# Second layer's cross attention: VectorE's other work spread between the maxima, part of it on Pool, values in quarters

## The chip, the core and the metric

The kernel is a two-layer decoder that runs as one program on one core of a Trainium2 chip. The engines are named as the profile names them: PE is TensorE (PEld its weight loads), DVE is VectorE, ACT is ScalarE, POOL is GpSimd, SP issues the transfers. The metric is the device time of one execution in microseconds. Timestamps in the rows are microseconds from the start of the span.

## The reference

Six blocks follow one another, each with a residual and a layer norm. The change touches the fifth, the cross attention of the second layer, for B = 4 batches of 512 queries and 1024 keys of the context, model width 256, 16 heads of 64:

```
xn = layernorm(x) * ln_gamma + ln_beta
q = xn @ w_q ;  k, v = split(context @ w_kv)
attn = softmax(q * 64**-0.5 @ k.T) ;  out = (attn @ v) @ w_out + b_out
x = layernorm(x + out * tanh(gate))
```

## The kernel before

The cross attention is `l1_cross_attention`. It goes over 32 pairs of heads: pair q has b, p = divmod(q, 8), so eight pairs make one batch. Every engine has its own instruction list, written out by hand in a loop over the pairs and, in each pair, over four stages s = 0 to 3. Engines wait for each other by counting semaphores only, and each takes its own list strictly in the order written.

The products are made of a high and a low part (the suffixes HI and LO): ACT rounds a tensor to its high part, DVE subtracts to get the low part, and PE multiplies high by low, low by high and high by high. So for each pair two ahead (q + 2) ACT makes the high part of the weights (`high_w`, L2603), DVE the low part (`low_w`, L2725), PE projects queries and keys (`project_q`, `project_k`), and ACT and DVE split these in turn (`high_q`, `high_k`, `low_q`, `low_k`).

The softmax subtracts a row maximum that comes from a rough product of the high parts. For the next pair (q + 1) PE makes eight rough products u = 0 to 7 (`rough`, L2924), each into banks 4 and 5. DVE reduces each to `half_max` (`half_maxima`, L2745), and after every second one takes the extreme of the two halves into `nm` (`maxima`). The next rough product waits for the half maxima of the one before, because there is only this pair of banks. The list ROUGH says in which stage they stand: 0 | 1, 2 | 3, 4 | 5, 6, 7. The first of a stage stands before the scores and the next one behind them (in stage 0 the only one stands behind). PE turns `nm` (`turn_maxima`) after stage 2 and in stage 3.

In each stage PE also does the scores of two key tiles of pair q (`scores`), ACT their exponentials (`exps`, into a ring of six tiles E), PE the weighted sum of the stage before (`weighted`, bank 6). Pool adds the exponentials up (`add`, L2553), seven additions of 128x1024 a pair. In stage 1 PE turns the sums of the pair before into denominators (bank 7), ACT keeps them (`keep_den`, L2657), DVE takes four reciprocals of 128 columns (`reciprocals`), and `normalise` (L2762) multiplies the pair's weighted sum by them into oT.

Around this lies work that comes once a batch. Values: V is made by `values` (L2916) on PE in units of six matmuls of 512 columns, kept by ACT (`keep_v`, L2626); one half of V (8 units) in p = 0 to 3, stages 0 and 2, and the first half of the next batch in p = 7, stages 0 to 2, in banks 4, 5 and 7. Output: `project_out` (L2988) has four chunks a batch, all in p = 1 of the next batch, and DVE adds each to the residual (`add_out`, L2787). Layer norm of the output: statistics in p = 2, the four tiles in p = 3 (`ln.apply`, L117). Layer norm of the next x: statistics in p = 4, its four tiles in p = 5, transposes (`turn_x`), `high_x`, `low_x`, `high_ctx` and `low_ctx` in p = 6. All this stands behind the stage's half maxima on DVE's list. Before the first pair a start does the first pair's projections, its eight rough products and the first 8 value units.

On DVE the order of a stage is: half maxima (and maxima) of the stage; in stage 0 two reciprocals and `normalise` of pair q - 2; in stage 2 two reciprocals of pair q - 1; in stage 1 `low_w`; the chunks; the norms; in stage 3 `low_q` and two `low_k`. On ACT `high_w` stands in stage 1 behind `keep_den`.

## Time and profile before

| | us |
|---|---|
| median of 3 runs | 3231.69 (3223.66 to 3248.86) |
| the profiled execution | 3228.81 |
| its span, first to last instruction | 3227.1 |
| the cross attention's pairs 0 to 29 in it | 1751.83 to 2746.99 |

A pair is counted here from one `low_q` on DVE to the next: pair q ends when `low_q` of pair q + 2 starts. A busy figure counts only the time in which the engine works. The granted clock is that of TensorE, as a share of full speed. Rows are given in the section below.

### The profile page before, as it was taken

The numbers are of one execution on the slowest core, as the hardware profiler recorded it, in microseconds if no ns is written. First come the engines' busy times: TensorE is split into PE (matmuls) and PEld (weight loads), VectorE is DVE, ScalarE is ACT, GpSimd is POOL, SyncE is SP. The second block draws the span as 40 slices with busy tenths as digits, with TensorE's granted clock in tenths as the row PEclk, the third lists the DMA queues.
The fourth block names the chain that finished last, engine by engine and source line by source line (L and its number), as shares of the span: only waits on it lengthen the run. The fifth ranks groups of instructions, "written<-read, shape, count | busy, mean of one in ns | idle before, by whom it ended". The sixth has DMA issues, their size and how long they took to land. (4 is left out here: it accounts for less than half of the span.)

```text
span 3227.1 us, 46377 instructions
## 1 busy us (share of the span) xinstructions
PE 2734.4 (85%) x17424; PEld 1843.0 (57%) x17424; DVE 1724.1 (53%) x3038; ACT 1405.9 (44%) x2587; POOL 1234.7 (38%) x796
## 2 busy tenths in 40 slices
PE   7999999797599937888876988988988998768994
PEld 5665665565599933555544545544544554447993
DVE  3444444433455555666765676566567657632334
ACT  5867676320144414555543444334334433213441
POOL 3656565210256520111122555454545545202331
PEclk9999999897699977899988999999999999977997
DMA  2000000200377836433301000000000000005663
GB/s 79 1 1 1 1 1 1 77 1 27 121 236 233 229 99 130 84 73 67 66 5 61 11 7 24 8 7 22 9 7 17 8 7 7 27 7 169 217 216 128
DMA packets 156717, 200.90 MB, mean 62 GB/s; under 512 B 29265, under 2 KB 123729, under 8 KB 156497
## 3 DMA queue, kind: packets, MB, share of 16 engines
q1 hardware_dynamic: 146496, 175.61, 19.7%
q0 software_dynamic: 8064, 22.03, 2.2%
q8 instruction: 141, 2.31, 0.3%
q10 hardware_dynamic: 1936, 0.30, 0.1%
q14 instruction: 80, 0.65, 0.1%
HBM read 166.96 MB, written 27.79 MB: 60 GB/s over the span
## 5 line engine op out<-in xcount | busy, mean ns | idle before, releaser
L2563 POOL TENSOR_TENSOR c_es<-c_es,c_E 128x1024 f32<-128x1024 f32 x186 | 442.9, 2381 | 315.4 <-ACT c_E L2649 301.7
L2747 DVE TENSOR_REDUCE c_half_max<-bank 128x2 f32<-128x1024 f32 x256 | 312.1, 1219 | 178.2 <-PE bank L2933 177.1
L2649 ACT ACTIVATE c_E<-bank 128x1024 f32<-128x1024 f32 x256 | 248.9, 1023 | 132.0 <-PE bank L2959 132.0
L1627 PE MATMUL bank<-e_w2s,e_hT 128*128 128x256 f32 x1344 | 303.5, 379 | 0.0
L1590 ACT ACTIVATE e_hT<-bank,e_b1s 128x256 f32<-128x256 f32 x336 | 159.4, 475 | 296.3 <-PE bank L1616 296.2
L2972 PE MATMUL bank<-c_E,c_V 128*64 128x512 f32 x1024 | 270.4, 652 | 0.0
L1627 PEld LDWEIGHTS bank<-e_w2s,e_hT 128*128 128x128 f32 x1344 | 249.0, 190 | 30.5
L1694 DVE TENSOR_TENSOR e_w1l<-e_w1s,e_w1h 128x2048 fp32r<-128x2048 f32 x42 | 96.3, 2293 | 271.3 <-ACT e_w1h L1582 271.3
L2959 PE MATMUL bank<-c_q_split,c_k_split 64*128 64x512 f32 x1536 | 220.5, 391 | 0.0
L1965 POOL TENSOR_TENSOR t_A<-t_keys_r,t_wT 128x512 f32<-128x512 f32 x64 | 65.4, 1054 | 394.0 <-ACT t_wT L2041 394.0
L2933 PE MATMUL bank<-c_k_split,c_q_split 64*128 64x512 f32 x512 | 122.8, 472 | 104.2 <-DVE c_half_max L2747 92.4
L1616 PE MATMUL bank<-e_xTh,e_w1l 128*128 128x256 f32 x672 | 197.8, 294 | 10.4 <-DVE e_xTl L1689 10.1
L241 POOL TENSOR_TENSOR a_es<-a_es,a_E 128x1024 f32<-128x1024 f32 x64 | 151.9, 2373 | 132.5 <-ACT a_E L321 127.7
L318 ACT ACTIVATE a_E<-bank,a_rn 128x512 f32<-128x512 f32 x256 | 161.1, 682 | 86.8 <-PE bank L588 86.8
L1616 PE MATMUL bank<-e_xTh,e_w1h 128*128 128x256 f32 x672 | 190.1, 283 | 0.0
L1616 PE MATMUL bank<-e_xTl,e_w1h 128*128 128x256 f32 x672 | 190.1, 283 | 0.0
L2017 ACT ACTIVATE t_E<-bank,t_nmax 128x128 f32<-128x128 f32 (+3 forms) x256 | 132.9, 527 | 87.8 <-DVE t_nmax L2134 86.5
L2959 PEld LDWEIGHTS bank<-c_q_split,c_k_split 64*128 64x128 f32 x1536 | 147.8, 185 | 29.9
L2933 PEld LDWEIGHTS bank<-c_k_split,c_q_split 64*128 64x128 f32 x512 | 50.8, 187 | 193.2 <-DVE c_half_max L2747 152.4
L1649 POOL DMA_INDIRECT y_rows<-e_o,m_target x84 | 84.8, 1009 | 198.7 <-DVE e_o L1712 167.1
L2560 POOL TENSOR_TENSOR c_es<-c_E 128x1024 f32<-128x1024 f32 x31 | 73.8, 2380 | 207.5 <-ACT c_E L2649 207.5
L2972 PEld LDWEIGHTS bank<-c_E,c_V 128*64 128x64 f32 x1024 | 66.1, 144 | 125.5 <-issue 99.9
(362 smaller groups left out, 5917.5 us busy)
## 6 DMA issues: line engine op xcount, KB each, us to landing
e_w1s<-in_dram SPq DMA_DIRECT2D x42, 1024.0 KB
e_w2s<-in_dram SPq DMA_DIRECT2D x42, 1024.0 KB, 7.1
e_row<-in_dram SPq DMA_DIRECT2D x88, 128.0 KB, 6.5
e_fetched<-y_rows SPq DMA_DIRECT2D x16, 512.0 KB, 8.1
t_QS<-t_parts SPq DMA_DIRECT2D x64, 128.0 KB, 4.9
t_KS<-t_parts SPq DMA_DIRECT2D x64, 128.0 KB, 6.9
c_w_raw<-in_dram SPq DMA_DIRECT2D x64, 128.0 KB, 2.3
c_ctx<-in_dram SPq DMA_DIRECT2D x4, 1024.0 KB, 12.3
```

The source lines that it names most:

```text
L241: pool.tensor_tensor(into, into, chunk, ALU.add).then_inc(es_ready, 1)
L318: act.activation(E[:, m % ER, h, :], bank[:, 2 * (k % 2) + h, :], ACT.Tanh, scale=rn[:, q % 3, k, 1, h:h + 1]).then_inc(tanh_ready, 1)
L1590: act.activation(hT[:, f, :], h_bank(f), ACT.Gelu, bias=b1s[:, u, f:f + 1]).then_inc(hT_ready, 1)
L1616: i = pe.matmul(h_bank(f), w[:, u, kc, f * P:f * P + P], x[:, u, kc, :], start=(kc == 0 and n == 0), stop=(kc == KC - 1 and n == 2))
L1627: i = pe.matmul(bank[:, 4 + 2 * u + t, 0:D], hT[:, f, t * P:t * P + P], w2s[:, u, f, :], start=(f == 0), stop=(f == FC - 1))
L2017: act.activation(E[:, n % 2, h, 0:keys], bank[:, u % 3, 0:keys], ACT.Exp, bias=nmax[:, n % 2, h:h + 1], accum_out=sums[:, n % 2, h:h + 1]) ...
L2563: pool.tensor_tensor(into, into, chunk, ALU.add).then_inc(es_ready, 1)
L2649: act.activation(E[:, m % ER, :, :], src, ACT.Exp).then_inc(e_ready, 1)
L2747: dve.tensor_reduce(half_max[:, u % 4, :], bank[:, 4:6, :], AX.X, ALU.max, negate=True).then_inc(half_ready, 1)
L2933: m = pe.matmul(bank[:, 4 + h, :], QS[rows, q % 2, HI, t * P:t * P + P], KS[rows, q % 2, HI, half * 512:half * 512 + 512], start=True, sto ...
L2959: m = pe.matmul(bank[:, 2 * (k % 2) + h, :], lhs, rhs, start=(n == 0), stop=(n == 3))
L2972: m = pe.matmul(bank[DH * h:DH * h + DH, 6, :], V[:, k, p * P + DH * h:p * P + DH * h + DH], E[:, (NS * q + k) % ER, h, :], start=(k == 0) ...
```

## The change

The amount of computation stays as it is. Four things are rearranged.

- Values: V is made in quarters of 256 columns. A unit is two key tiles of one quarter, 2 x 6 matmuls of 256 columns, always in bank 7; four units make a quarter, sixteen a batch. They stand in p = 0 to 5 (quarters 1 to 3) and in p = 6, stage 3, and p = 7, stages 0 to 2 (quarter 0 of the next batch). The start before the first pair does 4 units.
- On PE the units, chunks and turns of x move from behind the weighted sum to in front of it. The chunks are one each in stages 1 and 2 of p = 1 and 0 and 1 of p = 2, in bank 7.
- On DVE `low_w` moves from stage 1 to stage 0 (ACT's `high_w` with it, in front of `keep_av`), one reciprocal from stage 0 to the end of stage 3, and the norms are dealt out over p = 2 to 5 in smaller pieces.
- Pool takes `normalise` and, for every batch after the first, `low_ctx`. The constants (rstd) that it makes for the norms move to other pairs.

The diff, cut to its core (the class Norm only gets `stats_of`, `aggregate` and `apply_one`, which are its loops' bodies):

```diff
         def v_units(b, p, s):
-            if p < 4 and s in (0, 2):
-                return ((b, 1, 2 * p + s // 2, 7 if s == 0 else 4),)
-            if p == NP - 1 and b + 1 < B and s < 3:
-                return tuple((b + 1, 0, n, at) for n, at in zip(((0, 1, 2), (3, 4, 5), (6, 7))[s], (4, 5, 7)))
+            if p < 2 and (p, s) in ((0, 0), (0, 1), (0, 2), (1, 0)):
+                return ((b, 1, p * 3 + s),)
+            if p in (2, 3) and (p, s) in ((2, 2), (3, 0), (3, 1), (3, 2)):
+                return ((b, 2, (p - 2) * (1 + s)),)
+            if p in (4, 5) and s in (0, 2):
+                return ((b, 3, 2 * (p - 4) + s // 2),)
+            if b + 1 < B and (p, s) in ((6, 3), (7, 0), (7, 1), (7, 2)):
+                return ((b + 1, 0, (p - 6) * (1 + s)),)
             return ()
-        def out_chunks(b, p, s):
-            if p == 1 and b >= 1 and s < 3:
-                return (((0, 4),), ((1, 4), (2, 7)), ((3, 5),))[s]
-            return ()
+        def out_chunk(b, p, s):
+            return {(1, 1): 0, (1, 2): 1, (2, 0): 2, (2, 1): 3}.get((p, s)) if b >= 1 else None
         def _(pool):
...
+            def normalise(q):
+                b, p = divmod(q, NP)
+                pool.wait_ge(rec_ready, 4 * q + 4)
+                pool.wait_ge(avs_ready, q + 1)
+                if p == 0 and b >= 1:
+                    pool.wait_ge(out_ready, TC * b)
+                pool.tensor_tensor(oT[:, p, :], avs[:, q % 2, :], rec[:, :], ALU.mult).then_inc(oT_ready, 1)
+            def low_ctx(n):
+                b, kc = divmod(n, KC)
+                pool.wait_ge(cs_high, n + 1)
+                pool.tensor_tensor(CS[:, LO, kc, :], ctx_raw[:, :], CS[:, HI, kc, :].bitcast(F32), ALU.subtract).then_inc(cs_low, 1)
...
                     add(q, k)
-                    if k == 5 and p == 2 and b >= 1:
+                    if q >= 2 and k == (1 if p == 1 else 3):
+                        normalise(q - 2)
+                    if p == NP - 2 and b + 1 < B and k in (1, 3):
+                        low_ctx(KC * (b + 1) + k // 2)
+                    if k == 5 and p == 3 and b >= 1:
                         ln.rstd(g, pool, b - 1)
-                    if k == 5 and p == 4 and b + 1 < B:
+                    if k == 5 and p == 0 and b + 1 < B:
                         pre.rstd(g, pool, b + 1)
         def _(act):
...
                     exps(q, 2 * s + 1)
+                    for unit in v_units(b, p, s):
+                        keep_v(*unit)
+                    if p == NP - 2 and b + 1 < B and s < 2:
+                        high_x(b + 1, s)
+                        high_ctx(KC * (b + 1) + s)
+                    if s == 0 and later:
+                        high_w(q + 2)
                     if s == 0 and q >= 1:
                         keep_av(q - 1)
                     if s == 1:
                         if q >= 1:
                             keep_den(q - 1)
-                        if later:
-                            high_w(q + 2)
-                    for unit in v_units(b, p, s):
-                        keep_v(*unit)
         def _(dve):
...
+            def norms(b, p, s):
+                if b >= 1 and s == 1:
+                    if p in (2, 3):
+                        ln.stats_of(dve, b - 1, 2 * (p - 2))
+                        ln.stats_of(dve, b - 1, 2 * (p - 2) + 1)
+                    if p == 3:
+                        ln.aggregate(g, dve, b - 1)
+                    if p == 4:
+                        norm_out(b - 1, (0, 1, 2))
+                    if p == 5:
+                        norm_out(b - 1, (3,))
+                if b + 1 < B:
+                    if (p, s) == (0, 1):
+                        stats_of_x(b + 1)
+                    if (p, s) == (5, 1):
+                        normed_x(b + 1, (0, 1))
+                    if (p, s) == (5, 2):
+                        normed_x(b + 1, (2, 3))
...
+                    t = out_chunk(b, p, s)
+                    if t is not None:
+                        add_out(b - 1, t)
                     if s == 0 and q >= 2:
-                        reciprocals(q - 2, 2)
                         reciprocals(q - 2, 3)
-                        normalise(q - 2)
+                    if s == 0 and later:
+                        low_w(q + 2)
                     if s == 2 and q >= 1:
                         reciprocals(q - 1, 0)
                         reciprocals(q - 1, 1)
...
-                    if s == 1 and later:
-                        low_w(q + 2)
...
                     if p == NP - 2 and b + 1 < B and s < 2:
                         low_x(b + 1, s)
-                        low_ctx(KC * (b + 1) + s)
...
+                    norms(b, p, s)
                     if s == 3 and later:
                         low_q(q + 2)
                         low_k(q + 2, 0)
                         low_k(q + 2, 1)
+                    if s == 3 and 1 <= q < LAST:
+                        reciprocals(q - 1, 2)
         def _(pe):
...
                     if more:
                         rough(q + 1, after)
+                    for unit in v_units(b, p, s):
+                        values(*unit)
+                    t = out_chunk(b, p, s)
+                    if t is not None:
+                        project_out(b - 1, t)
+                    if p == NP - 2 and b + 1 < B and s < 2:
+                        turn_x(b + 1, s)
                     if s >= 1:
                         weighted(q, s - 1)
...
                     if more and last is not None:
                         rough(q + 1, last)
-                    for unit in v_units(b, p, s):
-                        values(*unit)
-                    if p == NP - 2 and b + 1 < B and s < 2:
-                        turn_x(b + 1, s)
-                    for t, at in out_chunks(b, p, s):
-                        project_out(b - 1, t, at)
```

## Rows read from the trace of the kernel before

**Rows 1.** The page: busy time, share of the span and instructions of each engine.

```profile
PE 2734.4 (85%) x17424; PEld 1843.0 (57%) x17424; DVE 1724.1 (53%) x3038; ACT 1405.9 (44%) x2587; POOL 1234.7 (38%) x796
```

**Rows 2.** Windows by batch: stretch, length, busy by engine (instructions), granted clock, DMA, GB/s.

```profile
1751.83:1997.68 245.85, 221.16 (x1197) 124.18 (x1196) 161.62 (x177) 108.33 (x147) 134.87 (x58) 0.97 0.05 14
...
1997.68:2547.08 549.40, 481.60 (x2545) 274.67 (x2545) 353.53 (x401) 220.01 (x300) 276.50 (x123) 0.96 0.04 11
...
2547.08:2746.99 199.91, 175.43 (x941) 100.49 (x940) 132.79 (x144) 76.78 (x104) 103.27 (x46) 0.97 0.03 7
```

**Rows 3.** Waits in the stage: who, for whom, total us, times, longest.

```profile
PEld bank L2933 <- DVE c_half_max L2747: 152.0, 99, 7.6
```

**Rows 4.** Windows by pair, columns as before: pairs 8, 9 and 20.

```profile
1997.68:2027.33 29.65, 27.10 (x151) 15.31 (x151) 20.03 (x23) 13.15 (x18) 16.69 (x8) 1.00 0.03 9
...
2027.33:2070.48 43.15, 41.12 (x215) 27.44 (x215) 21.11 (x26) 13.25 (x18) 18.94 (x9) 1.00 0.03 7
...
2417.57:2445.87 28.30, 24.20 (x139) 13.04 (x138) 21.31 (x30) 12.06 (x16) 17.80 (x10) 1.00 0.03 10
```

**Rows 5.** Timeline of PE, pair 20: start, us, line, shapes [idle before <- releaser].

```profile
2427.57 0.51 PE L2933 MATMUL bank<-c_k_split,c_q_split 64*128 64x512 f32 x2 [0.98 <-DVE c_half_max L2747]
...
2430.73 0.50 PE L2933 MATMUL bank<-c_k_split,c_q_split 64*128 64x512 f32 x2
...
2435.78 0.50 PE L2933 MATMUL bank<-c_k_split,c_q_split 64*128 64x512 f32 x2 [2.70 <-DVE c_half_max L2747]
...
2440.63 0.41 PE L2933 MATMUL bank<-c_k_split,c_q_split 64*128 64x512 f32 x2
...
2446.70 0.41 PE L2942 MATMUL bank<-ident,c_nm 128*128 128x128 f32 x2 [0.39 <-DVE c_q_split L2742]
```

**Rows 6.** Timeline of VectorE, pair 20.

```profile
2432.00 0.69 DVE L2727 TENSOR_TENSOR c_w_split<-c_w_raw,c_w_split 128x512 fp32r<-128x512 f32 x1 [1.68 <-ACT c_w_split L2607]
...
2432.61 1.40 DVE L99 BATCH_NORM_STATS2 c_pre_stats<-X 128x6 f32<-128x256 f32 x4
...
2436.32 1.23 DVE L2747 TENSOR_REDUCE c_half_max<-bank 128x2 f32<-128x1024 f32 x1 [0.49 <-PE bank L2933]
...
2437.46 1.75 DVE L2760 RECIPROCAL c_rec<-c_dn 128x128 f32<-128x128 f32 x2
```

**Rows 7.** Timeline of PE, pair 30, rough 4.

```profile
2762.36 0.39 PE L2933 MATMUL bank<-c_k_split,c_q_split 64*128 64x512 f32 x2
```

**Rows 8.** Timeline of VectorE, pairs 11 and 13: four tiles of each norm.

```profile
2119.69 5.55 DVE L117 TENSOR_SCALAR X<-c_ln_sum,c_ln_mean_var,c_ln_rstd 128x256 f32<-128x256 f32 x4
...
2185.38 3.40 DVE L117 TENSOR_SCALAR c_ln_sum<-X,c_pre_mean_var,c_pre_rstd 128x256 f32<-128x256 f32 x4
```

**Rows 9.** Windows of line L1616 alone (experts): matmuls of 256 columns.

```profile
900.00:903.80 3.80, 3.80 (x34) 3.80 (x34) 1.00 1.05 363
```

**Rows 10.** Timeline of PE, pair 14 (p=6).

```profile
2209.59 0.65 PE L2888 MATMUL bank<-ident,c_ln_sum 128*128 128x128 f32 x4
...
2215.22 0.50 PE L2933 MATMUL bank<-c_k_split,c_q_split 64*128 64x512 f32 x2 [2.69 <-DVE c_half_max L2747]
```

**Rows 11.** Groups by line, and two tiles with min/median/max ns.

```profile
L1965 POOL TENSOR_TENSOR t_A<-t_keys_r,t_wT 128x512 f32<-128x512 f32 x64 | 65.4, 1054 | 394.0 <-ACT t_wT L2041 394.0
...
L2753 DVE TENSOR_TENSOR c_nm<-c_half_max x128: 161/178/2317, 1736.3 to 2771.1; 128x2 f32<-128x2 f32 x128
...
L2727 DVE TENSOR_TENSOR c_w_split<-c_w_raw,c_w_split x32: 683/1508/1551, 1716.5 to 2733.0; 128x512 fp32r<-128x512 f32 x32
```

**Rows 12.** Timeline of ACT, pair 14 (p=6), stage 0.

```profile
2206.68 1.94 ACT L2649 ACTIVATE c_E<-bank 128x1024 f32<-128x1024 f32 x2 [0.53 <-PE bank L2959]
...
2210.29 0.78 ACT L2613 ACTIVATE c_xnT<-bank,c_gam_bet 128x512 f32<-128x512 f32 x1
...
2211.64 1.04 ACT L2601 ACTIVATE c_ctx_split<-c_ctx_raw 128x1024 fp32r<-128x1024 f32 x1
```

**Rows 13.** Timeline of Pool, pair 20: two sums of stage 1.

```profile
2426.81 4.87 POOL L2563 TENSOR_TENSOR c_es<-c_es,c_E 128x1024 f32<-128x1024 f32 x2 [1.07 <-ACT c_E L2649]
```

86 lines of the change are left out of this document (43 added, 43 removed).

## The prediction

> **What bounds the kernel now.** I read the page first [rows 1]: TensorE (PE) is busy 85% of the span and VectorE (DVE) 53%, so over the whole program PE is the engine to relieve. The change touches one stage only, the second layer's cross attention, so I cut the trace there: batch 0, batches 1 and 2, the first six pairs of batch 3 [rows 2]. In batches 1 and 2 PE works 481.6 of 549.4 us at a mean granted clock of 0.96; in the six pairs of the last batch it works 175.4 of 199.9. PE is the bound there, but it stands still for 68 us of batches 1 and 2, and part of its busy time is spent at the lower clock. The view of waits says on what: the weight load of the rough scores (L2933) waits for the half maxima on DVE, 152 us in 99 cases [rows 3]. Each rough product takes banks 4 and 5 and the next may start only when DVE has reduced them.
>
> The windows by pair give the price of PE's work at full clock [rows 4]. Pair 20 (p=4, no value unit) is busy 24.20 us in 28.30 at clock 1.00. Pair 8 (p=0, two value units) is busy 27.10: 1.45 a unit. Pair 9 (two units, four chunks of the output projection) is busy 41.12: 14.0 more, 3.5 a chunk.
>
> Where do pair 20's 4.1 us go? The timeline of PE shows three waits: 0.98 before rough 2, 2.70 before rough 4, 0.39 before a transpose [rows 5]. The 2.70 is a chain over three engines: DVE stands at the low weights until 2432.00, 1.68 us of it for ACT's high weights, which in the code come behind the denominators of the pair before; then it does the statistics of x to 2434.0 [rows 6], and only then the half maxima that rough 4 needs, although rough 3 was there at 2430.73. Pair 30 has no weights left to split: its rough 4 starts with no wait [rows 7]. That is the trace's own proof that the low weights in stage 1 cause the longest wait of a plain pair. Where the norm's four tiles follow them (pair 11, p=3), they hold DVE for 5.55 us more [rows 8].
>
> **The change, part by part.** I price each pair as PE's work at full clock plus the waits that I expect to stay.
>
> *PE's work.* A value unit was 6 matmuls of 512 columns, 1.45 us; it is now 12 of 256 columns. The experts' stage has that form: 34 matmuls in 3.80 us at full clock, 0.112 each [rows 9], so 12 take 1.34. I take 1.45, no change; were each to cost what one of 512 does (1.45 / 6 = 0.24), a unit would be 2.9, but the row shows half of that. Units per pair are now 3,1,1,3,2,2,1,3, and the four chunks stand two each in p=1 and p=2. The first batch's start does 4 units instead of 8; they lie there between roughs that DVE paces, so I count no gain, and 4 more units fall in the last batch. A plain pair is 24.20 + the 0.39 transpose wait, which stays (low q still follows the last maxima) = 24.6. Two turns of x in p=6 cost 2 x 0.65 = 1.3 [rows 10]. A middle batch: 8 x 24.6 + 16 x 1.45 + 4 x 3.5 + 1.3 = 235.3. Batch 0 has no chunks (-14.0), and pair 0 has no last weighted sum nor denominators: 2.8, rough 2 to rough 3 less the rough itself [rows 5]; 218.5. Six pairs of the last batch: 6 x 24.6 + 12 x 1.45 + 14.0 = 179.0.
>
> *Waits that go.* The low weights move to stage 0, behind one reciprocal; normalise goes to Pool and one reciprocal to the end of the pair. Ahead of half maximum 1 stood two reciprocals and a normalise, 2.6 us; now 0.9 (two take 1.75 [rows 6]) plus the low weights, 0.68 to 1.55 [rows 11]. I leave 0.5 of the 0.98 wait before rough 2. Its cover is the value unit that nearly every pair now has between rough 0 and rough 1; without it (p=6) high weights end too late and the wait is longer, below. The 2.70 before rough 4 goes. In stage 2 DVE still has two reciprocals, as before. Statistics take 0.4 a tile and now lie two and two in p=2 and p=3, behind half maximum 2, where DVE waits for rough 3 anyway; nothing.
>
> *Waits that stay or are new.* Three tiles of the norm's output in p=4, and one with two of the next x in p=5, still follow half maximum 2. Four cost 5.55 and 3.40 [rows 8]; three about 5.1 and 3.1. Free time there: rough 2 to rough 3 is 3.16, of which half maximum 2 takes 1.7, leaving 1.9 until the next can start, and 0.5 of slack before rough 4. So p=4 waits 5.1 - 2.4 = 2.7, p=5 about 2.0, between 0.7 and 2.7.
>
> p=6 is the worst. Let E be the end of exponentials 0 and 1 (2208.62 in pair 14). ACT now does the high x and high context before the high weights: 2.4 [rows 12]. At E+2.4 Pool starts the low context (2.4, as its equal sized sums, two of which take 4.87 [rows 13]), which I price with DVE's low weights waiting behind it (+0.7), Pool's next sum before the low x (2.4 + 0.7), then half maximum 1 (1.4): rough 2 at E+10. PE could start it at 2215.22 - 2.69 = E+3.9 [rows 10]. That is 6.1 of wait, where there were 2.69 twice. So p=6 gains nothing.
>
> Normalise on Pool: 128x512, two inputs, as L1965's 1.05 us [rows 11]; Pool is busy 276.5 of 549.4 us in batches 1 and 2 [rows 2], so 1.05 x 31 and six low contexts fit beside it. What could queue behind it: DVE's reciprocals of stage 2 wait for it, priced as a rival.
>
> Whether an operation of DVE with two inputs in SBUF really stands still for a whole Pool instruction matters. The rows say it can: the two-column nm takes 0.16 to 2.32 and the low weights 0.68 to 1.55 [rows 11]. The Trainium skill (SBUF — State Buffer, Who interferes with whom) says the same as a rule: VectorE and GpSimd share one port pair by an exclusive lock, and the later of the two blocks for the whole instruction. The rule speaks against moving work onto Pool, since each microsecond there is one in which DVE may be shut out; the trace agrees with it in these durations. By the rule p=4 to p=6 cost what I priced; without it the sum is rival 2's.
>
> **Sum.** Waits in a middle batch: 2.7 + 2.0 + 6.1 + 5 x 0.5 = 13.3, so 248.6. Batches 1 and 2: 549.4 - 2 x 248.6 = 52.2. Batch 0: p=5 has no output tiles, so 6.1 + 7 x 0.5 = 9.6, 228.1 against 245.9: 17.8. Last six pairs: 2.7 + 5 x 0.5 = 5.2, 184.2 against 199.9: 15.7. Pair 30 loses its wait before rough 2: 1.0. Together 86.7 us. The profiled execution takes 3228.8 (span 3227.1), so 3142; the median of the runs shown is 2.9 above it, so I predict **3145 us**.
>
> With no waits but the 0.39 the gain would be 78.8 + 27.4 + 20.9 + 1 = 128, so 3104: a lower bound that nothing in the change reaches. If no wait went away: 3232.
>
> **Rivals.**
> 1. *The wait grows again in stage 2.* With Pool fuller and work closer together, nm stands behind Pool's sums oftener (0.16 to 2.32), ahead of half maximum 4, two reciprocals and half maximum 5. There is no slack in a pair with nothing after rough 4: rough 4 to rough 6 is 4.85 [rows 5], and 0.5 until the maximum starts, 1.2, the reciprocals' 1.75, 1.2 and 0.15 to the next rough make 4.8. For: the durations in [rows 11]. Against: most pairs have a unit in stage 2, 1.45 more slack. Price: 1.5 a pair x 31 = 46; 3191.
> 2. *No standing behind Pool* (DVE slips in between two sums): p=4, p=5 wait 0.5 each, p=6 1.9 (E+2.4, high weights 0.6, low weights 0.7, low x 0.7, half maximum 1.4 = E+5.8). 7.9 less in batches 1 and 2, 4.2 in batch 0, 2.2 in the last: 22; 3123. Against: the 2.32 [rows 11].
> 3. *The wait only moves.* Low weights in stage 0 stand behind Pool's first sum and a late high weights on ACT, so rough 2 waits for what rough 4 waited for. Price: of the plain pair's 3.7 about 0.5 is gained: 31 x 0.5 = 16; 3216. Against: the unit in stage 0 delays rough 1 by 1.45.
> 4. *Slower: Pool's normalise comes too late.* Two sums of stage 1 and then normalise end 1.0 before DVE reaches the reciprocals of stage 2 (2426.8 + 4.9 + 1.1 = 2432.8 [rows 13], against 2433.8 in pair 20 without its wait). If Pool goes into the stage two sums behind (4.8), each pair waits 4.8 - 1.0 = 3.8; 31 x 3.8 = 118 more than my sum: 3263. It decides from 2.8 us a pair, 3.8 of lateness. For: Pool's load rises in p=0 and p=6. Against: it idles half of batches 1 and 2.
>
> 5. *The smaller matmuls cost as much as the large ones.* Then a unit takes 2.9, 1.45 more on each of 60 units in the loop: 87 us, the whole gain; 3232. Against: the 0.112 of [rows 9], no worse per column than 1.45 for six of 512.
>
> The Trainium skill (Perfetto Trace Analysis, Optimizing Tensor Performance) holds that larger matmuls are more efficient than smaller, which speaks for rival 5; the trace does not agree for this form.
>
> **How the numbers follow.** Chances: forecast 0.50, rival 1 0.22, rival 2 0.14, rival 3 0.07, rival 4 0.05, rival 5 0.02. The runs of before spread over 0.8%, so I call 1% about what a measurement can tell from no change: 3199 is the border. Forecast, rival 2 and most of rival 1 lie below it: faster 0.82. Rivals 3 and 5 and the rest of rival 1 (0.04): within 1%, 0.13. Rival 4: slower 0.05. The forecast's own range is 3125 to 3170. The range of 8 in 10 takes in rivals 1 and 2 with some room, and leaves out 3 to 5 and the lower bound: 3108 to 3200.
>
> **What would show it.** Right: rough 4 starts without a wait in plain pairs; the wait of L2933 for the half maxima falls from 152 to some 50 us; pairs p=0 and p=7 take about 29, p=1 and p=2 about 33.5 each, p=4 and p=5 about 30; the clock is at 1.00 in most pairs; the longest wait is in p=6 before rough 2. Wrong: reciprocals waiting for normalise on Pool (rival 4), units longer than 1.7 us, nm with a mean well over 1 us (rival 1), or low weights that end after rough 1 has landed (rival 3).

## The result and the profile after

The changed kernel takes 3153.72 us (median of four runs, 3151.16 to 3159.57) where the kernel before takes 3232.77: a recorded ratio of 0.9731, interval 0.9698 to 0.9764 (the two medians divide to 0.9755, which lies inside it). The prediction was 3145, with 3108 to 3200 as its range. The profiled execution of the changed kernel is its slowest run, 3159.57, and its attention begins some 7.6 us later than in the trace of before (the first `low_q` at 1736.25 against 1728.62), out of stages that the change does not touch. So everything below is read in the stage itself: the **start** from the first `low_q` to the second, and the **stretch** from the second to the last (pairs 0 to 29).

First the page's line of PE, then windows of the changed kernel: the start, batch 0, batches 1 and 2, the first six pairs of batch 3. They answer to [rows 1, 2], in the same columns.

```profile
PE 2735.4 (87%) x17808; PEld 1874.9 (59%) x17808; DVE 1683.2 (53%) x3002; ACT 1407.5 (45%) x2587; POOL 1290.7 (41%) x832
...
1736.25:1764.73 28.48, 21.21 (x88) 15.48 (x87) 13.12 (x16) 5.47 (x10) 0.00 (x0) 0.68 0.06 20
1764.73:1993.60 228.87, 217.25 (x1294) 129.10 (x1293) 156.32 (x169) 108.70 (x147) 146.98 (x66) 0.98 0.05 15
1993.60:2495.13 501.53, 474.87 (x2737) 286.18 (x2737) 331.69 (x381) 220.71 (x300) 307.11 (x143) 0.97 0.04 12
2495.13:2678.12 182.99, 178.18 (x1038) 108.45 (x1037) 118.49 (x138) 79.57 (x108) 111.20 (x52) 0.99 0.03 8
```

The stretch fell from 995.16 to 913.39 us, by 81.8 us; PE's standing still in it (length less busy) fell from 117.0 to 43.1, which is 73.9 of the 81.8, and its busy time from 878.2 to 870.3. The start, whose window in the trace of before follows, grew by 5.3 us, with the clock at 0.68 in place of 1.00:

```profile
1728.62:1751.83 23.21, 21.35 (x89) 13.93 (x88) 13.12 (x16) 7.75 (x14) 0.00 (x0) 1.00 0.07 25
```

The waits of the changed kernel in the whole attention, which answer to [rows 3]: the rough product's weight load, 152.0 us in 99 cases, is at 70.7 in 47. The product itself waited 92.4 us in 41 cases before, the first line here, and waits 39.3 in 17 now.

```profile
PE bank L2933 <- DVE c_half_max L2747: 92.4, 41, 7.2
```

```profile
PEld bank L2981 <- DVE c_half_max L2776: 70.7, 47, 5.9
PE bank L2981 <- DVE c_half_max L2776: 39.3, 17, 5.5
```

The pairs of batch 1, in us from `low_q` to `low_q`:

| | p=0 | 1 | 2 | 3 | 4 | 5 | 6 | 7 | batch |
|---|---|---|---|---|---|---|---|---|---|
| before | 29.65 | 43.15 | 32.98 | 37.30 | 29.59 | 32.56 | 35.35 | 36.19 | 276.8 |
| forecast | 29.45 | 33.55 | 33.55 | 29.45 | 30.2 | 29.5 | 33.45 | 29.45 | 248.6 |
| after | 28.93 | 32.99 | 33.02 | 28.97 | 31.75 | 31.62 | 35.09 | 28.97 | 251.3 |

### The profile page after: what moved, and what is told of

It is laid out like the page before. It is cut to its first block and busy times, and to the rows that moved or that the text cites. A ratio compares the mean times of both kernels' runs of the same rounds, so it can differ in the third digit from the quotient of the medians.

```text
span 3157.7 us, 47150 instructions
## 1 busy us (share of the span) xinstructions
PE 2735.4 (87%) x17808; PEld 1874.9 (59%) x17808; DVE 1683.2 (53%) x3002; ACT 1407.5 (45%) x2587; POOL 1290.7 (41%) x832
## 5 line engine op out<-in xcount | busy, mean ns | idle before, releaser
L1636 PEld LDWEIGHTS bank<-e_w2s,e_hT 128*128 128x128 f32 x1344 | 249.0, 190 | 30.5
L3020 PE MATMUL bank<-c_E,c_V 128*64 128x512 f32 x1024 | 254.4, 618 | 0.0
L2981 PE MATMUL bank<-c_k_split,c_q_split 64*128 64x512 f32 x512 | 118.8, 459 | 39.3 <-DVE c_half_max L2776 39.3
L330 ACT ACTIVATE a_E<-a_E 128x1024 f32<-128x1024 f32 x128 | 135.5, 1058 | 4.1
L1625 PEld LDWEIGHTS bank<-e_xTh,e_w1l 128*128 128x128 f32 x672 | 129.2, 192 | 12.3 <-issue 11.3
```

The lines of the kernel that those rows point to most:

```text
L330: act.activation(E[:, m % ER, :, :], E[:, m % ER, :, :], ACT.Exp, scale=CLAMP * DH ** -0.5).then_inc(e_ready, 1)
L1625: i = pe.matmul(h_bank(f), w[:, u, kc, f * P:f * P + P], x[:, u, kc, :], start=(kc == 0 and n == 0), stop=(kc == KC - 1 and n == 2))
L1636: i = pe.matmul(bank[:, 4 + 2 * u + t, 0:D], hT[:, f, t * P:t * P + P], w2s[:, u, f, :], start=(f == 0), stop=(f == FC - 1))
L3020: m = pe.matmul(bank[DH * h:DH * h + DH, 6, :], V[:, k, p * P + DH * h:p * P + DH * h + DH], E[:, (NS * q + k) % ER, h, :], start=(k == 0) ...
```

## The experiments

Every kernel ran in four executions or more, beside the kernel before, except one that is marked. The kernel before has another median in each session (first row), so rows compare by their ratios and not by their medians. The runs of one kernel spread by some 6 to 24 us, so of two kernels that lie close, the stage in the profile tells more than the totals. Each stretch is that of one profiled execution, and the clock in a few pairs differs from profile to profile: the five pairs p=4 and p=5 with three tiles in one stage (batches 1 to 3) take 152.2 to 158.3 us together in four kernels that leave them alone. Differences of some 6 us between stretches are therefore not clear of noise.

| kernel | median | ratio to before (interval) | start | stretch |
|---|---|---|---|---|
| before | 3232.8 to 3247.0 | 1 | 23.21 | 995.16 |
| the change | 3153.7 | 0.9731 (0.9698 to 0.9764) | 28.48 | 913.39 |
| low weights alone moved | 3161.5 | 0.9749 (0.9712 to 0.9786) | 23.18 | 925.44 |
| high weights alone moved | 3200.1 | 0.9857 (0.9827 to 0.9888) | 25.24 | 960.25 |
| change, low weights back | 3244.7 | 1.0016 (0.9997 to 1.0035) | 28.49 | 1005.33 |
| change, units behind the weighted sum | 3241.2 | 0.9997 (0.9982 to 1.0013) | 28.47 | 1001.70 |
| change, normalise back | 3155.8 | 0.9733 (0.9693 to 0.9774) | 28.45 | 907.80 |
| change, norms bundled | 3159.6 | 0.9764 (0.9735 to 0.9794) | 28.46 | 919.58 |
| change, low context back | 3144.9 | 0.9709 (0.9668 to 0.9750) | 27.84 | 904.73 |
| change, Pool's sums over half (one run) | 3131.6 | | 27.49 | 885.36 |
| change, 8 units in the start | 3150.0 | 0.9720 (0.9685 to 0.9755) | 23.28 | 907.27 |
| change, other order in p=6 | 3146.9 | 0.9698 (0.9659 to 0.9737) | 29.18 | 901.96 |
| change, norms' tiles on ACT | 3132.5 | 0.9664 (0.9623 to 0.9706) | 27.73 | 893.20 |
| the last three together | 3125.9 | 0.9642 (0.9603 to 0.9681) | 25.61 | 879.89 |

### Which part carries the gain: the low weights taken out, and put in alone

To the changed kernel:

```diff
# ACT
-                    if s == 0 and later:
-                        high_w(q + 2)
...
                         if q >= 1:
                             keep_den(q - 1)
+                        if later:
+                            high_w(q + 2)
# DVE
-                    if s == 0 and later:
+                    if s == 1 and later:
                         low_w(q + 2)
```

> The changed kernel with ScalarE's high part and VectorE's low part of the next weights back in stage 1, as before; all else stays changed. My theory: the wait that went from rough 4 of the plain pairs (2.70 us in the trace of before, gone in the trace of after) is this subtraction standing in front of half maximum 3. So it comes back in every pair, less what a unit or chunk in stage 1 covers: in the changed kernel p=0, 1, 2 and 3 have a unit of 1.45 us or a chunk there, in p=7 too. I expect some 1 to 1.5 us more in those pairs, 2.7 more in the rest, and 2 to 3 more in p=4 and p=5, where the norms stand there already: 30 pairs at about 1.7, some 50 us slower than the changed kernel (3200). The rival (the gain came from the order of the units and from the quarters, and the place of the subtraction is worth little): within 10 us of the changed kernel.

Measured: 3244.7, the whole gain lost (the ratio to the kernel before, 1.0016, is not clear of 1). The stretch grew by 92 us where I expected some 50, and the rival's 10 is far off. The other way round, the kernel before with this one edit reversed (`high_w` and `low_w` to stage 0):

> The kernel before with one edit: ScalarE's high part and VectorE's low part of the next weights move from stage 1 to stage 0. Units, chunks, norms, normalising product and reciprocals stay where they were. The rival that the wait only moves (3216 us in my prediction): the wait of 2.70 us before rough 4 of a plain pair goes and the one of 0.98 before rough 2 grows by as much as the subtraction takes (1.23 to 1.68 us), since VectorE has the product and two reciprocals there too; some 1 us a pair gained or less, 0 to 30 us faster than before. My theory says that both are needed, the subtraction in stage 0 and stage 0 emptied: so this alone gives 10 to 30 us of the 79.

Measured: 3161.5, so the stretch fell by 69.7 of the change's 81.8 us. Both my figure (10 to 30 us) and the rival's (0 to 30) were far too low: one edit gives nearly all of the gain. The rest of the change is worth 12.1 us in the stretch and costs 5.3 in the start, 6.8 in all; the ratios, 0.9749 and 0.9731, don't tell it from nothing.

The windows of the stretch, before and with the edit alone, say what the 69.7 us are (the columns of [rows 2]):

```profile
1751.83:2746.99 995.16, 878.18 (x4680) 499.33 (x4679) 647.94 (x719) 405.12 (x551) 514.64 (x225) 0.97 0.04 11
```

```profile
1755.20:2680.64 925.44, 857.47 (x4682) 494.67 (x4680) 616.43 (x719) 404.62 (x551) 513.80 (x225) 0.99 0.04 12
```

PE stands still for 68.0 us in place of 117.0, which is 49.0 of them; the other 20.7 are the same matmuls in less busy time, at a mean clock of 0.99 in place of 0.97.

Why so much? First the groups of VectorE's low weights in the stretch (line, tiles, count | busy, mean ns | idle before them and what ended it), before and with the edit alone:

```profile
L2727 DVE TENSOR_TENSOR c_w_split<-c_w_raw,c_w_split 128x512 fp32r<-128x512 f32 x30 | 36.5, 1217 | 73.1 <-ACT c_w_split L2607 73.0
```

```profile
L2727 DVE TENSOR_TENSOR c_w_split<-c_w_raw,c_w_split 128x512 fp32r<-128x512 f32 x30 | 23.9, 797 | 0.2
```

DVE stood 73 us before this subtraction, waiting for ACT's high part, and everything behind it on DVE's list stood too. In stage 0 it waits for nothing, and it is shorter: 0.80 us on average in place of 1.22. The plain pair 20 that the prediction was read from then has one wait left on PE for the half maxima, before rough 2:

```profile
2382.34 0.50 PE L2933 MATMUL bank<-c_k_split,c_q_split 64*128 64x512 f32 x2 [1.57 <-DVE c_half_max L2747]
```

The 2.70 before rough 4 [rows 5] is gone and 0.98 has become 1.57. So the rival of the moved wait is right about 0.59 us of 2.70, and wrong about the rest.

With the low weights back in stage 1 of the changed kernel, pair 8 (p=0) shows the chain in one line of each engine: ACT's copy of the denominators and the high weights behind it, DVE's low weights, and PE's rough 4 with the unit after it.

```profile
2021.59 0.60 ACT L2691 ACTIVATE c_dn<-bank 128x512 f32<-128x512 f32 x1 [2.14 <-PE bank L3032]
2022.09 0.62 ACT L2636 ACTIVATE c_w_split<-c_w_raw 128x512 fp32r<-128x512 f32 x1
...
2022.74 1.15 DVE L2756 TENSOR_TENSOR c_w_split<-c_w_raw,c_w_split 128x512 fp32r<-128x512 f32 x1 [4.27 <-ACT c_w_split L2636]
...
2026.80 0.50 PE L2981 MATMUL bank<-c_k_split,c_q_split 64*128 64x512 f32 x2 [2.96 <-DVE c_half_max L2776]
2027.23 2.76 PE L2967 MATMUL bank<-c_wv,c_ctx_split 128*128 128x256 f32 x12
```

PE's denominators release ACT's copy, ACT then makes the high weights, DVE then the low ones, then x's statistics, then the half maximum that rough 4 needs. The units that now stand ahead of the weighted sum push the denominators later still: DVE's wait for the high weights is 104.2 us in this kernel, against 73.0 before, and longest (4.27) in the pairs with a unit in stage 1. Yet PE stands still a little less than in the kernel before (109.5 us against 117.0); that the stretch is 10 us longer than before is busy time (895.8 against 878.2) at a mean clock of 0.95 against 0.97. The parts don't add: the low weights alone give 69.7, all the rest without them costs 10.2, both together give 81.8.

### Is it the wait for ACT, or the subtraction's place on DVE?

The kernel before, with the ACT half of the edit alone:

```diff
+                    if s == 0 and later:
+                        high_w(q + 2)
                     if s == 0 and q >= 1:
                         keep_av(q - 1)
                     if s == 1:
                         if q >= 1:
                             keep_den(q - 1)
-                        if later:
-                            high_w(q + 2)
```

> The kernel before with one edit on ScalarE alone: the high part of the next weights is made in stage 0, behind the exponentials, instead of in stage 1 behind the copy of the denominators. VectorE's subtraction of the low part stays in stage 1, where it was. In the kernel before VectorE idles 73.0 us for this high part, 29 times, in the stretch of pairs 0 to 29, with half maximum 3 queued behind; with both moved to stage 0 that stretch fell by 69.7 us. My theory as it now stands: it is the wait for ScalarE that cost the time, since the high part stood behind the copy of the denominators, which stand behind TensorE's weighted sum. Then this one line gives most of it: VectorE's wait for the high part goes to nearly nothing, the stretch falls by 55 us or more, total 3160 to 3185. The rival (it is VectorE's own place for the subtraction, 0.68 us and its queue in front of half maximum 3): the wait before rough 4 shrinks by the 1.68 us of the wait at most in few pairs, the stretch falls by less than 30 us, total over 3210.

Measured: 3200.1; the stretch fell by 34.9 us, half of the 69.7, between what the two theories said (by the ratios, 1.4 of the 2.5 per cent). DVE's wait for the high part is gone altogether, and yet rough 4 of pair 20 still waits 2.23. The group of the low weights shows one reason:

```profile
L2727 DVE TENSOR_TENSOR c_w_split<-c_w_raw,c_w_split 128x512 fp32r<-128x512 f32 x30 | 54.7, 1823 | 0.0
```

```profile
2415.72 0.49 PE L2933 MATMUL bank<-c_k_split,c_q_split 64*128 64x512 f32 x2 [2.23 <-DVE c_half_max L2747]
```

In stage 1 the subtraction runs beside Pool's sums and takes 1.82 us on average; in stage 0, mostly in a gap of those sums, 0.80 (above). That is 1.03 us a pair, 30.8 over 30 pairs, and the stretches differ by 34.8; but the two figures are near each other by chance, for the gain doesn't lie in every pair. Summed over the batches it is 21.3 us in p=3, 11.7 in p=4, 4.5 in p=2 and 1.5 in p=6; p=1 and p=7 gain 0.4 and nothing, p=0 and p=5 lose 1.7 and 2.8. In p=0 and p=1 the slower subtraction costs no wait before rough 4. Pair 11 (p=3) shows what happens behind it, first with the high weights alone moved, then with both:

```profile
2109.41 1.72 DVE L2727 TENSOR_TENSOR c_w_split<-c_w_raw,c_w_split 128x512 fp32r<-128x512 f32 x1
2111.05 7.77 DVE L117 TENSOR_SCALAR X<-c_ln_sum,c_ln_mean_var,c_ln_rstd 128x256 f32<-128x256 f32 x4
...
2120.10 0.80 PE L2933 MATMUL bank<-c_k_split,c_q_split 64*128 64x512 f32 x2 [6.86 <-DVE c_half_max L2747]
```

```profile
2102.36 4.25 DVE L117 TENSOR_SCALAR X<-c_ln_sum,c_ln_mean_var,c_ln_rstd 128x256 f32<-128x256 f32 x4
...
2107.89 0.50 PE L2933 MATMUL bank<-c_k_split,c_q_split 64*128 64x512 f32 x2 [1.72 <-DVE c_half_max L2747]
```

The four tiles take 7.77 us behind the low weights, beside four sums of Pool in a row, and 4.25 without them in front, beside two; the wait before rough 4 is 6.86 or 1.72. In p=5 it goes the other way: in pair 13 the four tiles behind the low weights fall into a gap of Pool's sums and take 1.37 us, and without the low weights in front 2.55. So about half of the edit's worth is ACT's order, and the other half is the low weights' place on DVE, above all which of Pool's sums the norms behind them meet. How much of this second half is Pool's and how much the queue alone, no run separates: none has the kernel before with shorter sums. The prediction charged the low weights 0.68 to 1.55 in stage 0 and set nothing against the place that they left. In its sum p=3 falls (37.30 to 29.45) with the tiles moved away; with the low weights alone moved p=3 takes 29.9 us with all four tiles still in it.

### The place of the units on PE

```diff
# PE; the chunks and the turns of x move with the units
-                    for unit in v_units(b, p, s):
-                        values(*unit)
...
                     if s >= 1:
                         weighted(q, s - 1)
                     elif q >= 1:
                         weighted(q - 1, 3)
+                    for unit in v_units(b, p, s):
+                        values(*unit)
...
                     if s == 1 and q >= 1:
                         denominators(q - 1)
```

> The changed kernel with TensorE's units of values, chunks and turns put back behind the weighted sum, in front of the denominators, so that the half maxima still have them as cover. My theory: the place within the stage matters little as long as they stand in front of rough 2 (or the stage's last rough): within 10 us of the changed kernel. What they cover is the half maximum and the low weights on VectorE; moved behind the weighted sum they run in the same gap. The rival (their place right behind the first rough is what frees bank 7 in time): the rough step or ScalarE's copy of the unit waits for the bank, 1 us and more in each of 20 pairs, over 20 us slower.

Measured: 3241.2, again the whole gain lost. My theory fell. The rival's size held (over 20 us), but not the waits that it named. In the timeline of PE, pair 8 (31.92 us in place of 28.93) shows three waits that the changed kernel has not:

```profile
2016.58 0.50 PE L2981 MATMUL bank<-c_k_split,c_q_split 64*128 64x512 f32 x2 [0.88 <-DVE c_half_max L2776]
2021.36 1.08 PE L3032 MATMUL bank<-c_es,ones 128*64 128x512 f32 x4 [0.78 <-ACT c_V L2660]
2029.21 0.41 PE L2990 MATMUL bank<-ident,c_nm 128*128 128x128 f32 x2 [0.78 <-ACT c_V L2660]
...
2013.46 0.60 ACT L2660 ACTIVATE c_V<-bank 128x512 f32<-128x512 f32 x1 [2.69 <-PE bank L2967]
2013.95 0.63 ACT L2636 ACTIVATE c_w_split<-c_w_raw 128x512 fp32r<-128x512 f32 x1
...
2014.61 0.69 DVE L2756 TENSOR_TENSOR c_w_split<-c_w_raw,c_w_split 128x512 fp32r<-128x512 f32 x1 [2.56 <-ACT c_w_split L2636]
```

Neither a rough product nor ACT's copy waits for bank 7 here. The two of 0.78 are other products on it: the denominators and the turned maxima use it right behind the unit and wait for ACT's copy, which the weighted sum covered. The 0.88 is the old chain in a new place: ACT's list has the unit's copy ahead of the high weights, the unit is now late, and so are the high weights, the low ones and half maximum 1. The three make 2.44 of the pair's 2.99. The prediction named the units only as cover for DVE; their place also sets when ACT's list goes on.

### What left DVE: normalise and the norms in pieces

Normalise back on DVE in stage 0 (p=2: stage 1), off Pool's list:

```diff
# POOL
-                    if q >= 2 and k == (1 if p == 1 else 3):
-                        normalise(q - 2)
# DVE
                         reciprocals(q - 2, 3)
+                    if s == (1 if p == 2 else 0) and q >= 2:
+                        normalise(q - 2)
```

> The changed kernel with the normalising product back on VectorE, in stage 0 as before (for p=2 in stage 1, behind the add of chunk 3). VectorE waits there for ScalarE's high part of the weights anyway (0.69 us in the trace of after), so most of the product's duration is hidden by that, and rough 2 stands behind a unit in p=0, 1, 2, 3 and 7. My theory: within 10 us of the changed kernel, with p=6 shorter by up to 1.3 us because Pool has a product less. The rival (what the change did off VectorE is where the gain is): the product's 1.3 us comes back before rough 2 in each plain pair, 30 pairs, some 30 to 40 us slower than the changed kernel.

The norms as four and four tiles again (statistics in p=2 and p=4, tiles in p=3 and p=5, stage 1):

```diff
# DVE; Pool's constants for the norms move back with them
-                    if p in (2, 3):
-                        ln.stats_of(dve, b - 1, 2 * (p - 2))
...
+                if b >= 1 and (p, s) == (2, 1):
+                    ln.stats(g, dve, b - 1)
+                if b >= 1 and (p, s) == (3, 1):
+                    norm_out(b - 1, range(TC))
+                if b + 1 < B and (p, s) == (4, 1):
+                    stats_of_x(b + 1)
+                if b + 1 < B and (p, s) == (5, 1):
+                    normed_x(b + 1, range(TC))
```

> The changed kernel with the two layer norms bundled as before: four statistics and the aggregates in p=2 and four tiles of the output's norm in p=3, the statistics of the next batch in p=4 and four of its tiles in p=5, all in stage 1. My theory: the pieces only share out the same wait. The changed kernel waits 2.58 us before rough 4 in p=4 and 2.58 in p=5 of the first batches; with the bundle p=3 gets four tiles behind a unit of 1.45 us, p=4 about 1 us, p=5 the four tiles with nothing to cover them: the sum over p=2 to p=5 changes by less than 3 us a batch, within 10 us in all. The rival (norms in pieces are a part of the gain of their own): 3 us and more a batch worse, over 10 us slower.

Measured: 3155.8 and 3159.6, both within 10 us of the change, as expected; the stretch is 5.6 us shorter with normalise back and 6.2 longer with the norms bundled. Neither move off DVE or into pieces is what made the kernel faster. Normalise back costs some 0.2 us in p=0 and the like, and takes 5.8 and 6.1 off p=4 and p=5, summed over the four batches. Pool's list is shorter there: three tiles of p=4 take 3.96 where they take 5.12 in the changed kernel, and the wait before rough 4 is 1.42 in place of 2.58. My detail on p=6 was wrong: it became longer, not shorter (34.4 to 35.6 us, 33.9 to 35.1 in the changed kernel). With the norms bundled, p=4 falls to 28.0 us in batches 1 and 2, and p=3 and p=5 rise to 30.5 and 34, so the work is shared out and little is gained, as the first theory had it.

### Does DVE stand behind Pool?

Pool's running sum of exponentials over the first head alone (the second head's share is left out):

```diff
-                    pool.tensor_tensor(into, into, chunk, ALU.add)
+                    pool.tensor_tensor(into[:, 0, :], into[:, 0, :], chunk[:, 0, :], ALU.add)
```

> The changed kernel with Pool's running sum of the exponentials taken over the first head's columns alone: the second head's sums are left out, so Pool's part is about half as long and VectorE's instructions are the same. My theory of p=4 to p=6: VectorE's two-input instructions, and the low parts that stand behind Pool's context subtraction, are slower or later because Pool works beside them. Then the waits before rough 4 in p=4 and p=5 (2.58 us each in the trace of after) and before rough 2 in p=6 (5.47) shrink, p=4 to under 1 us and p=6 to about 3; Pool's normalising product comes earlier, which nobody waits for. The rival (VectorE's own work is too long there, Pool has no part): the waits keep their size, 2.58, 2.58 and 5.47, within 0.3 us, and the time stays within 5 us.

Measured: 3131.6, the stretch 28.0 us shorter, with DVE's own list unchanged. The two-column nm in the stretch, the three tiles and rough 4 of p=4 (pair 12), and in the second also rough 2 of p=6; first the changed kernel, then this one:

```profile
L2782 DVE TENSOR_TENSOR c_nm<-c_half_max 128x2 f32<-128x2 f32 x120 | 66.8, 556 | 4.1
...
2129.60 5.12 DVE L126 TENSOR_SCALAR X<-c_ln_sum,c_ln_mean_var,c_ln_rstd 128x256 f32<-128x256 f32 x3
...
2135.99 0.50 PE L2981 MATMUL bank<-c_k_split,c_q_split 64*128 64x512 f32 x2 [2.58 <-DVE c_half_max L2776]
```

```profile
L2782 DVE TENSOR_TENSOR c_nm<-c_half_max 128x2 f32<-128x2 f32 x120 | 32.5, 271 | 4.1
...
2127.93 2.99 DVE L126 TENSOR_SCALAR X<-c_ln_sum,c_ln_mean_var,c_ln_rstd 128x256 f32<-128x256 f32 x3
...
2132.20 0.49 PE L2981 MATMUL bank<-c_k_split,c_q_split 64*128 64x512 f32 x2 [0.45 <-DVE c_half_max L2776]
...
2185.47 0.80 PE L2981 MATMUL bank<-c_k_split,c_q_split 64*128 64x512 f32 x2 [4.42 <-DVE c_half_max L2776]
```

Three tiles of p=4 take 2.99 in place of 5.12 and the wait before rough 4 goes from 2.58 to 0.45; p=4 and p=5 give 22.0 us of the 29.0 that start and stretch lose together. The changed kernel itself shows the same in p=5: two tiles beside Pool's sums, and two in the next stage with Pool idle:

```profile
2162.68 3.76 DVE L126 TENSOR_SCALAR c_ln_sum<-X,c_pre_mean_var,c_pre_rstd 128x256 f32<-128x256 f32 x2
2171.39 0.63 DVE L126 TENSOR_SCALAR c_ln_sum<-X,c_pre_mean_var,c_pre_rstd 128x256 f32<-128x256 f32 x2
```

In p=6 I expected about 3 and found 4.42: Pool's low context is a whole 128x1024 subtraction there also in this kernel. The Trainium skill (SBUF — State Buffer, Who interferes with whom) says that an exclusive lock on shared ports lets one of the two engines through at a time, and that a `tensor_reduce` of VectorE, and any of its instructions with at most one SBUF input outside the two-port modes, is left alone. The trace agrees: half maxima stay at 1.15 to 1.23 us beside any of Pool's work, and nm, tiles and subtractions stretch.

### What holds p=6

The low context back on DVE:

```diff
# POOL
-                    if p == NP - 2 and b + 1 < B and k in (1, 3):
-                        low_ctx(KC * (b + 1) + k // 2)
# DVE, p=6
                         low_x(b + 1, s)
+                        low_ctx(KC * (b + 1) + s)
```

> The changed kernel with the subtraction that makes the next context's low part back on VectorE, behind low_x; p=6 of three batches alone has it. In the trace of after VectorE's low_w takes 2.51 us and low_x 2.82 there, beside Pool's subtraction of 2.38 and its sums. My theory: Pool is in the way there rather than a help; without its subtraction low_w and low_x shorten to about 1.3 and 1.7, and the wait before rough 2 falls from 5.47 us to 3 to 4, though the context's own subtraction comes behind and makes a later wait: within 5 us in all, the pair p=6 1 to 3 us shorter. The rival (Pool takes work off VectorE): the pair p=6 is 1.3 us longer or more.

ACT's high weights ahead of the high x and context, and both low x in stage 1:

```diff
+                    if s == 0 and later:
+                        high_w(q + 2)
                     if p == NP - 2 and b + 1 < B and s < 2:
                         high_x(b + 1, s)
                         high_ctx(KC * (b + 1) + s)
-                    if s == 0 and later:
-                        high_w(q + 2)
...
-                    if p == NP - 2 and b + 1 < B and s < 2:
-                        low_x(b + 1, s)
+                    if p == NP - 2 and b + 1 < B and s == 1:
+                        low_x(b + 1, 0)
+                        low_x(b + 1, 1)
```

> The changed kernel with another order in p=6: ScalarE makes the high part of the next weights ahead of the high parts of the turned input and context, and VectorE takes both low_x in stage 1 instead of one in stage 0 and one in stage 1. My theory: the 5.47 us before rough 2 of p=6 is the two low parts standing in stage 0 one behind the other, late since ScalarE's high_w comes third. With the new order the wait falls to under 2 us and some of it comes back before rough 4 (behind two low_x): p=6 takes 29 to 31 us instead of 33.9 to 35.1, three pairs, 9 to 15 us faster. The rival (the sum of VectorE's work in p=6 decides, not its order): the wait moves from rough 2 to rough 4 in full and the pair stays within 1 us.

Timelines of p=6 in batch 1 (pair 14): the changed kernel, the low context on DVE, the new order.

```profile
2189.45 2.51 DVE L2756 TENSOR_TENSOR c_w_split<-c_w_raw,c_w_split 128x512 fp32r<-128x512 f32 x1 [1.54 <-ACT c_w_split L2636]
2191.89 2.82 DVE L2761 TENSOR_TENSOR c_x_split<-c_xnT,c_x_split 128x512 fp32r<-128x512 f32 x1
...
2195.99 0.79 PE L2981 MATMUL bank<-c_k_split,c_q_split 64*128 64x512 f32 x2 [5.47 <-DVE c_half_max L2776]
```

```profile
2178.68 0.69 DVE L2749 TENSOR_TENSOR c_w_split<-c_w_raw,c_w_split 128x512 fp32r<-128x512 f32 x1 [1.54 <-ACT c_w_split L2629]
2179.29 0.68 DVE L2754 TENSOR_TENSOR c_x_split<-c_xnT,c_x_split 128x512 fp32r<-128x512 f32 x1
2179.89 1.22 DVE L2745 TENSOR_TENSOR c_ctx_split<-c_ctx_raw,c_ctx_split 128x1024 fp32r<-128x1024 f32 x1
...
2182.39 0.50 PE L2975 MATMUL bank<-c_k_split,c_q_split 64*128 64x512 f32 x2 [2.66 <-DVE c_half_max L2769]
```

```profile
2186.77 0.50 PE L2982 MATMUL bank<-c_k_split,c_q_split 64*128 64x512 f32 x2 [0.41 <-DVE c_half_max L2776]
2194.72 0.49 PE L2982 MATMUL bank<-c_k_split,c_q_split 64*128 64x512 f32 x2 [1.84 <-DVE c_half_max L2776]
```

The low context moved to Pool shuts DVE out for longer than it saves: without it the two low parts take 1.37 in place of 5.33 us, the context's own part takes 1.22, and the wait is 2.66 in place of 5.47. The three pairs p=6 lose 9.1 us together, about 3 each, against the rival's 1.3 more; this move of the change is a loss by the trace (the ratios, 0.9709 and 0.9731, overlap). The new order brings p=6 to 30.9 us, 10.3 off three pairs, within the 9 to 15 expected. In both the clock in these pairs is 0.94 to 1.00, and 0.90 in the changed kernel, so a part of either gain is busy time.

### The start

```diff
-            if p < 2 and (p, s) in ((0, 0), (0, 1), (0, 2), (1, 0)):
+            if b >= 1 and (p, s) in ((0, 0), (0, 1), (0, 2), (1, 0)):
                 return ((b, 1, p * 3 + s),)
...
# PE
             for u in range(NS):
-                if u % 2 == 0:
-                    values(0, 0, u // 2, u // 2)
+                values(0, u // 4, u % 4, u % 4)
```

> The changed kernel with 8 units of values (quarters 0 and 1 of the first batch) made in the start, between the rough steps of the first pair, and none in the first batch's p=0 and p=1. The start from the first low_q to the second took 23.21 us before and 28.48 after, with a granted clock of 1.00 before and 0.50 from 1748 to 1764 us after. My theory: the four units taken out left TensorE idle between the rough steps, its clock fell, and the start lost 5 us. With 8 units it takes 23 to 24 us at a clock of 1.0, and p=0 and p=1 lose four units of 1.45 us at most: 5 to 11 us faster than the changed kernel. The rival (the start is bound by VectorE's half maxima and the clock follows from elsewhere): the start stays at 28 us or grows by the four units, and the sum stays within 3 us.

```profile
1734.79:1758.07 23.28, 21.49 (x136) 17.32 (x135) 13.12 (x16) 7.75 (x14) 0.00 (x0) 1.00 0.07 23
```

With 8 units the start takes 23.28 us, as before, at clock 1.00: 21.49 us of PE's time, where the changed kernel's four units less take 21.21 at 0.68. So four units in the start are free here, and taking them out lost 5.2 us. Eight units don't always hold the clock: with the high weights alone moved and in the last kernel below, which have eight, the start is at 0.91 and 0.90 and takes 25.24 and 25.61 us; with four it is at 0.67 to 0.75 in every kernel. The first batch's p=0 and p=1 are 2.1 and 0.3 shorter without their four units; with the start and a higher clock in p=4 and p=5 of this run, start and stretch are 11.3 shorter; by the ratios the gain is some 3.6 us, less than the 5 to 11 expected. The Trainium skill (TensorE: Matmul & The Clock Gate, What's actually happening) has the array at one of two levels, the lower one when it has been idle; the rows agree on the levels: the changed kernel's start is at 0.50 from 1748 us on. The engine was not wholly idle before that: in the 10.2 us at 1.00 PE worked 7.3 and stood still at most 1.48 at a time, for the half maxima.

### The norms' tiles on ACT, and all three together

```diff
# ACT: tile * rstd + (-mean * rstd), both made by Pool; gone from DVE's norms
+                act.activation(out, of, ACT.Identity, bias=shift[name][:, 1, t:t + 1],
+                               scale=norm.rs[:, t:t + 1]).then_inc(norm.x_ready, 1)
```

> The changed kernel with the 24 tiles of the two norms that stand in p=4 and p=5 moved to ScalarE (scale by the reciprocal deviation, bias from a product that Pool makes), with the statistics left on VectorE. My theory: p=4 and p=5 wait 2.58 us before rough 4 because three tiles (5.12 us in all) stand in front of the half maximum on VectorE. With them gone those waits go and the pairs take 27.5 to 28.5 us, instead of 30.2 to 33: 6 pairs by 2 to 4 us, 12 to 24 us faster than the changed kernel. The rival (ScalarE is nearly full and its exponentials come later, so the weighted sums wait instead): within 5 us, or slower.

> The last three edits together on the changed kernel: eight units in the start, the other order in p=6, the norms' tiles on ScalarE. If the three causes are separate, the gains add: 5 to 11, 9 to 15 and 12 to 24 us, so 26 to 50 us faster than the changed kernel, about 3115. If they share one cause (the clock in p=4 to p=6, say), the sum is less than the parts by more than 10 us.

Measured: 3132.5 and 3125.9; the first is some 22 us by the ratios, within the 12 to 24 expected. Two tiles on ACT take 1.08 us beside Pool's sums, and each of the 24 takes 0.59, whatever Pool does; p=4 and p=5 have no wait on the half maxima and take 27.28 to 27.33 us. First that row and p=4 of batch 1 with the tiles on ACT, then the stretch with all three:

```profile
2120.28 1.08 ACT L2679 ACTIVATE X<-c_ln_sum,c_shift_ln,c_ln_rstd 128x256 f32<-128x256 f32 x2
...
2106.15:2133.43 27.28, 26.46 (x161) 15.93 (x162) 18.27 (x22) 15.07 (x22) 17.82 (x9) 1.00 0.04 11
```

```profile
1759.46:2639.35 879.89, 851.92 (x5018) 512.31 (x5017) 586.60 (x661) 417.01 (x575) 567.14 (x271) 1.00 0.04 13
```

Start and stretch lose 36.4 us against the changed kernel, where the three alone lose 11.3, 10.7 and 20.9: 42.9. By the ratios it is some 29 us, at the low end of the 26 to 50 expected; the total of 3125.9 is 11 above the 3115. So the causes are nearly separate; 2.3 of the difference is a start at clock 0.90 in that run. PE stands still for 28.0 of 879.9 us, and the clock is 1.00.

## Why the prediction was right, and where it was not

**The view and the mechanism held.** The low weights in stage 1, to which the prediction traced the 2.70 before rough 4, are the bulk of the gain, and pair 30 pointed the right way [rows 6, 7]. It was not quite the proof that the prediction calls it, for it has no statistics of x either: pair 28, with low weights and without statistics, waits 0.88 us before rough 4 and 1.76 more before roughs 5 to 7. The proof is the run with the low weights alone moved. The prediction did not see that half of that gain comes from the place of the low weights on DVE, most of it in p=3 and p=4, where the norms behind them met Pool's sums, nor that a part of it (20.7 of 69.7 us) is PE's clock. The stage's pairs came out at 228.9, 251.3, 250.2 and 183.0 against 228.1, 248.6, 248.6 and 184.2. The median is 8.7 above the forecast; stretch (3.9) and start (5.3) make 9.2. That the batches came so close is in part luck: in batch 1 the pairs without tiles or turns came out 2.6 us under the forecast, and p=4 to p=6 5.3 over it.

**The start was mis-sized.** The step "I count no gain" for four units fewer is 5.3 us on the wrong side. That the units lie between roughs that DVE paces is right; that the clock falls to 0.68 without them was left out.

**The waits in p=4 to p=6 were sized well, the clock was left out.** 2.58 before rough 4 in p=4 (forecast 2.7), 2.58 in p=5 (2.0), 5.47 in p=6 (6.1). But the pairs were priced at full clock, and behind these waits it falls in most of these pairs. Windows of p=4 in batches 1 and 2, p=5 in batch 2 and p=6 in batch 1; PEclk is the third figure from the end:

```profile
2117.51:2149.26 31.75, 28.79 (x163) 16.94 (x163) 23.75 (x24) 13.26 (x18) 17.90 (x9) 0.95 0.03 9
2368.88:2399.06 30.18, 27.22 (x163) 16.03 (x163) 23.73 (x25) 13.26 (x18) 17.88 (x9) 1.00 0.03 10
2399.06:2432.02 32.96, 29.99 (x163) 17.51 (x163) 24.30 (x26) 13.24 (x18) 17.88 (x9) 0.90 0.03 9
2180.88:2215.97 35.09, 29.25 (x158) 15.91 (x158) 23.02 (x23) 17.04 (x23) 23.22 (x11) 0.90 0.12 38
```

The first three have the same wait of 2.58 or 2.59 and take 31.75, 30.18 and 32.96: the clock alone is worth 1.6 to 2.8 us a pair. It was hidden by the 0.5 a pair charged for a wait before rough 2, which in batches 1 to 3 is nowhere in p=0 to p=3 and p=7 (28.9 and 33.0 for 29.45 and 33.55).

**Normalise on Pool** was priced at 1.05 us and takes 1.34 on average; nobody waits for it. **The units** are no dearer than before, as priced: from a unit's start to the next product in pair 8 takes 1.60 us before and 1.61 after.

**The rivals.** Rival 1 fell: nm's mean went down, from 764 to 556 ns in the stretch, and rough 6 waits at most 0.22 us. Rival 2, no standing behind Pool, fell by the half sums. Rival 3 is right for 0.59 of the 2.70 where the low weights alone are moved, and for nothing in pair 29 of the changed kernel, which has no tiles and waits for no half maximum. Rivals 4 and 5 fell: reciprocals wait for nothing in stage 2, and the units cost what they did. Of the signs, "to some 50 us" for the rough products' wait was too hopeful (70.7).

**Right sum, wrong shares.** The forecast spread the gain over many edits; the runs show one edit with 69.7 of 81.8 us, two edits (normalise, norms in pieces) within the noise, one that loses (low context on Pool, 9.3), and one, the place of the units, that is worth 88 us in the changed kernel, whose ACT list copies a unit ahead of the high weights, and isn't needed with the lists of before: there the low weights alone give their 69.7 with the units behind the weighted sum.

## What to carry to other kernels

When an engine waits on another in strict lists, ask which instruction stands behind the wait and which stood in front of its releaser: making one operand a stage earlier, on two lists, gave 69.7 us of 81.8, and a dozen moves of work between engines and stages the rest. Before work is given to Pool, look at what DVE does beside it; a two-input or tile operation there cost more here than was taken away, while ACT's tiles did not stretch. An idle gap of PE can be worth filling even where PE is not the bound: the start ran at a clock of 0.68 with four units and at 1.00 with eight.

## What the runs showed that I had not expected

- The same subtraction of 128x512 on DVE takes 0.68 us alone, 1.82 on average beside Pool's sums in stage 1 and up to 2.82 behind a Pool subtraction; two tiles of 128x256 take 0.63 and 3.76.
- Two edits that each undo the whole gain by themselves: the gains of single edits in strict lists do not add, nor do the losses.
- Fewer products can take longer: the start with four units takes 28.48 us, with eight 23.28.
